# One more weight group split by transfers, and an earlier clamp, sine and cosine, in an eight-core LRU and mixture-of-experts layer

## The chip, the cores and the metric

The kernel runs on the 8 cores of one Trainium2 chip. Each core takes two of the 16 sequences (512 tokens of 128 features) and all weights; the cores exchange nothing. The metric is the device time in microseconds of the slowest core, the median of several runs. The profile is of one execution and shows the slowest of its cores, core 5, unless another core is named.

## The reference, cut to what matters

```python
xn  = layernorm(x)                                  # x: 16 x 256 x 128
out = x + lru(xn) + ffn(xn)
# lru: complex linear recurrence over time, per hidden channel
lam = exp(-exp(nu_log) + 1j*exp(theta_log))         # angle theta*t: sine and cosine
h_t = lam*h_(t-1) + (B_re + 1j*B_im)*gamma @ xn_t
lru = real(h @ C.T) + xn*D_skip
# ffn: 64 routed experts (best 8 of 4 best groups of 8), inner width 88, and a shared one of 176
expert_e = silu(xn @ Wg_e.T) * (xn @ Wu_e.T) @ Wd_e.T
ffn      = sum_e weight_e * expert_e + silu(xn @ Sg.T) * (xn @ Su.T) @ Sd.T
```

Every expert is computed for every token and weighted; the weight is zero for those not chosen.

## The kernel before, in words

**Units and groups.** The inner columns of all experts are cut into 44 units of 128 columns, four to a group: groups 0 to 10 are units 2 to 45. Units 0 and 1 are the shared expert. For each unit PE makes a gate product and an up product (weights against the turned tokens, 128x512 results in PSUM), ACT takes the silu of the gate, DVE multiplies the up product with the routing weights (`up`) and with the silu (`product`), and PE multiplies the result with the down weights, all units added in one bank `p_y`. The down product of a unit trails its gate by some units (`DOWN_TRAIL`), and the high part on ACT trails too (`HI_TRAIL`).

**Three passes.** Each factor is split into a high part, rounded to the matmul's format, and a low part, the remainder. `three_passes` (lines 1007 to 1011) issues high x high, low x high and high x low: three 128x512 matmuls per product. So weights and the units' results need both parts. For a unit ACT writes the high part (`hi`, line 663), and POOL (`lo`, line 523) or DVE (lines 921, 927) subtracts it.

**Two ways to split weights.** A group's weights are 128 x 1536 floats, 768 KB, in three blocks (gate, up, down): block b is kind b % 3 of group b // 3. Groups 0 to 3 come raw: SP loads them (lines 413 to 422) into a ring of four raw buffers, ACT copies each block with rounding (`block_hi`, line 621), POOL subtracts (`block_lo`, line 478). Group 0's down weights are used raw. Groups 4 to 10 (`SUMMED_GROUPS`) are split by transfers: `high_part` on POOL issues a transfer that rounds into the high part (line 485), `negate` on ACT writes its negative into the low part (line 639), and `low_part` on POOL waits for that and issues a transfer that adds the raw weights onto it (line 490). A gate product of a group's first unit waits for that group's adding transfer (`wait_block_lo`). The parts lie in a ring of five groups.

**The order of the work** is written out by hand; every engine runs its own list, and a waiting instruction holds all behind it on its engine. POOL: blocks 1, 3 and 4, then the products of the first five units (`pre_product`, line 507) around blocks 6 and 7, the rates of the LRU (`powers`), the low part of the LRU weights (`lru_lo`, line 494), and then a loop over units 5 to 44 that does in this order: `low_part` of `LOW_SLOT`, `high_part` of `HIGH_SLOT`, the unit's low part, the blocks of `SLOT_OF`, and one step of the LRU from `between`. ACT loops over all units: silu, early copies, high parts that are due, LRU moves, the blocks of `head` and `SLOT_OF`, `negate` of `NEGATE_SLOT`, one step of `recurrence`. A slot is the unit at which a step stands in these loops. With GU = 4, group i is negated at slot 4i - 6 and its adding transfer is issued at slot 4i - 7 of POOL's loop; group i's high transfer is issued at slot 4i - 12 from group 6 on, once the down product of the last unit of group i - 5 is done; group 4's at slot 5, group 5's at slot 9.

**Sine and cosine.** The LRU's angles are reduced on ACT and DVE, clamped on POOL (`clamp`, line 529, slot 15), and turned into sine (lines 675, 676, slot 18 of ACT) and cosine (line 682, slot 19); the drive tables follow at slot 20 (lines 689, 690), and POOL's first rotation waits for them at its slot 18.

Of the kernel before, what the change touches and what calls it, by code (L numbers as in the profile page):

```python
# [50 lines left out]
def after(eng, semaphore, steps, name):  # L51

    eng.wait_ge(semaphore, steps.index(name) + 1)


def build(nc, x_tok, x_feat, small, shared_down, lru_mats, routed, out):
# [3 lines left out]
    PG = E // NG  # L60
    R = P // E
    GROUPS, _, KINDS, GU, _ = routed.shape
    SC = shared_down.shape[1]
    SH = 48
# [16 lines left out]
    HI_TRAIL = ((16, 3), (U, 2))  # L81
    DOWN_TRAIL = ((7, 7), (10, 6), (11, 5), (12, 6), (13, 7), (14, 5), (15, 4), (40, 5), (U, 4))
    FULL_GROUPS = (0,)
    SUMMED_GROUPS = range(4, GROUPS)
    W_RING = 5
    RAW_RING = 4
    HALF_T = T // 2
    assert D == P and R * E == P and SUB * E <= 512

# [1 line left out]
    with ctx:  # L91
        def sb(name, shape, dt=F32):
            return ctx.enter_context(nc.sbuf_tensor(name, shape, dt))
# [40 lines left out]
        lru_w = [sb(f"lru_w_{h}", [P, 4, P], F32R) for h in ("hi", "lo")]  # L134
        raw_w = sb("raw_w", [P, RAW_RING, KINDS, W])
        w_parts = [sb(f"w_{h}", [P, W_RING, KINDS, W], F32R) for h in ("hi", "lo")]
# [19 lines left out]
        def col(k):  # L156
            return cols[:, k:k + 1]
# [86 lines left out]

        RAW_GROUPS = [i for i in range(GROUPS) if i not in SUMMED_GROUPS]

# [5 lines left out]
        def raw_block(b):  # L252
            i, kind = divmod(b, KINDS)
            return raw_w[:, RAW_GROUPS.index(i) % RAW_RING, kind, :]

        def group_parts(i, h):
            return w_parts[h][:, i % W_RING, :, :].rearrange("p k w -> p (k w)")

        def group_source(i):
            return routed[i].rearrange("p k c m -> p (k c m)")  # L260
# [24 lines left out]
        FULL = [u for u in range(U) if u < SC or (u - SC) // GU in FULL_GROUPS]  # L285
        SPLIT = [u for u in range(U) if u not in FULL]
        HEAD_BLOCKS = [0, 1, 3, 4, 6, 7]
        SLOT_OF = {9: 7, 10: 8, 5: 9, 8: 10, 11: 11}
        HIGH_SLOT = {5: 4, 9: 5} | {GU * i - 12: i for i in SUMMED_GROUPS[2:]}
        NEGATE_SLOT = {12: 4} | {GU * i - 6: i for i in SUMMED_GROUPS[1:]}  # L290
        LOW_SLOT = {10: 4} | {GU * i - 7: i for i in SUMMED_GROUPS[1:]}
        LATER_BLOCKS = sorted(SLOT_OF, key=SLOT_OF.get)
        BLOCK_ORDER = HEAD_BLOCKS + LATER_BLOCKS

# [4 lines left out]
        def slot_blocks(u):  # L299
            return [b for b in LATER_BLOCKS if SLOT_OF[b] == u]  # L300

# [3 lines left out]
        def wait_block_lo(eng, b):  # L305
            if b // KINDS in SUMMED_GROUPS:
                eng.wait_ge(low_summed[b // KINDS], 16)
            elif b == 0:
                eng.wait_ge(first_lo_ready, 1)
            else:  # L310
                eng.wait_ge(w_lo_ready, BLOCK_ORDER.index(b))
# [97 lines left out]
        def _(sp):  # L409
# [10 lines left out]
            sp.dma_start(raw_lru[:, :, :], lru_mats).then_inc(lru_loaded, 16)  # L420
            for i in RAW_GROUPS[2:RAW_RING]:
                sp.dma_start(raw_w[:, i, :, :].rearrange("p k w -> p (k w)"), group_source(i)).then_inc(raw_loaded[i], 16)
# [8 lines left out]
        def _(pool):  # L431
# [21 lines left out]
            def rates():  # L453
                pool.wait_ge(small_loaded, 16)
                pool.tensor_tensor(cols[:, NU:THETA + 1], col(BASE_E).to_broadcast([P, 2]),
                                   cols_in[:, NU_LOG:THETA_LOG + 1], ALU.pow).then_inc(rates_step, 1)
                after(pool, rates_step, RATES, "rates")
                pool.tensor_scalar(col(THETA_TURNS), col(THETA), 1 / (2 * PI), None, ALU.mult)
                pool.tensor_scalar(col(NEG_NU), col(NU), -1.0, None, ALU.mult)
                pool.tensor_scalar(col(NEG_2NU), col(NU), -2.0, None, ALU.mult).then_inc(rates_step, 1)  # L460

            def powers():
                after(pool, rates_step, RATES, "exponents")
                pool.tensor_tensor(cols[:, DECAY:E2 + 1], col(BASE_E).to_broadcast([P, 2]),
                                   cols[:, NEG_NU:NEG_2NU + 1], ALU.pow).then_inc(rates_step, 1)
# [9 lines left out]
            def block_lo(b):  # L475
                wait_block_hi(pool, b)
                wait_part_free(pool, b)
                pool.tensor_tensor(block_part(b, 1), raw_block(b), block_part(b, 0).bitcast(F32),  # L478
                                   ALU.subtract).then_inc(w_lo_ready, 1)

            def high_part(i):

                if i >= W_RING:
                    pool.wait_ge(y_done, last_unit(i - W_RING) + 1)
                pool.dma_start(group_parts(i, 0), group_source(i)).then_inc(high_loaded[i], 16)

            def low_part(i):

                pool.wait_ge(negated, i - SUMMED_GROUPS[0] + 1)
                pool.dma_start(group_parts(i, 1), group_source(i), accum_op=ALU.add).then_inc(low_summed[i], 16)  # L490

            def lru_lo():
                pool.wait_ge(lru_hi_ready, 1)
                pool.tensor_tensor(lru_w[1][:, :, :], raw_lru[:, :, :], lru_w[0][:, :, :].bitcast(F32),
                                   ALU.subtract).then_inc(lru_lo_ready, 1)
# [6 lines left out]
            def pre_product(u):  # L502

                pool.wait_ge(silu_ready, u + 1)
                pool.wait_ge(early_ready, u + 1)
                place = early_silus[u][0:rows(u), :]
                pool.tensor_tensor(place, place, early_ups[u][0:rows(u), :], ALU.mult).then_inc(pre_ready, 1)

            for b in HEAD_BLOCKS[1:4]:
                block_lo(b)  # L510
                if b == 1:
                    rates()
            for u in range(EARLY - 1):
                pre_product(u)
            for b in HEAD_BLOCKS[4:]:
                block_lo(b)
            pre_product(EARLY - 1)
            powers()
            lru_lo()

            def lo(u):
# [73 lines left out]
            def state_lo_im():  # L595
                state_lo(1)

            between = {10: gamma, 15: clamp, 18: re_cos, 20: im_sin, 22: im_cos, 23: re_sin, 24: in_re, 26: in_im,
                       29: out_re_cos, 30: out_im_sin, 32: h_re, 33: out_re_sin, 34: out_im_cos, 36: h_im, 37: state_lo_re,
                       40: state_lo_im}  # L600
            for u in range(EARLY, U - 1):
                if u in LOW_SLOT:
                    low_part(LOW_SLOT[u])
                if u in HIGH_SLOT:
                    high_part(HIGH_SLOT[u])
                if u in POOL_LO:
# [7 lines left out]
        def _(act):  # L614
            act.preload_act_table(ACT.Sigmoid)

            def block_hi(b):
                act.wait_ge(first_loaded[b] if b < KINDS else raw_loaded[b // KINDS],
                            16)
                wait_part_free(act, b)  # L620
                act.copy(block_part(b, 0), raw_block(b)).then_inc(w_hi_ready, 1)  # L621
# [14 lines left out]
            def negate(i):  # L636

                act.wait_ge(high_loaded[i], 16)
                act.activation(group_parts(i, 1), group_parts(i, 0).bitcast(F32), ACT.Copy, scale=-1.0).then_inc(  # L639
                    negated, 1)  # L640
# [83 lines left out]
            def state_hi_im():  # L724
                state_hi(1)

            recurrence = {6: weight_out, 8: angle, 9: turns, 10: whole_turns, 23: decay_table, 18: sine, 19: cosine,
                          20: drive_tables, 37: state_hi_re, 40: state_hi_im}
            DRIVE_OUT_SLOTS = [11, 14]

# [5 lines left out]
            for u in range(U):  # L736
# [8 lines left out]
                for b in head.get(u, []) + slot_blocks(u):  # L745
                    block_hi(b)
                if u in NEGATE_SLOT:
                    negate(NEGATE_SLOT[u])
                if u == 8:
# [454 lines left out]
```

## Time and profile before

| what | value |
|---|---|
| median of three runs | 114.67 us (114.44 to 115.14) |
| the profiled execution | 114.67 us, of which span of core 5: 112.9 us |
| spans of the eight cores | 111.9 to 112.9 us |
| granted TensorE clock | 0.998 to 1.000 on every core |
| PE busy | 107.9 us (96%), 461 matmuls |
| DVE, ACT, POOL busy | 86.2, 75.1, 84.4 us |
| transfers | 15.33 MB read, 139 GB/s on average |

The time lies 1.77 us above the span: what stands before the first and behind the last instruction. A matmul is shown from its start to its modelled end and overlaps the next, so the distance of two starts is the pace of PE, not the duration. Times on an engine's timeline are microseconds from the span's start; in brackets stands the idle time ahead of the instruction and what ended it.

### The profile page before, as it was taken

What the parts mean: (1) busy time and instruction counts of PE and PEld (TensorE: products, weight loads), DVE (VectorE), ACT (ScalarE), POOL (GpSimd) and SP (SyncE); (2) the same over time, 40 slices, a digit from 0 to 9 for tenths busy, and PEclk for the clock granted to TensorE, in tenths of its full rate; (3) what the DMA queues carried; (4) which work ended last, traced back from release to release, by engine and by line L of the source; (5) the groups of instructions that cost most, each with busy time, mean ns of one, the idle gap of its engine ahead of it and who ended that gap; (6) DMA issues with size and microseconds to landing.
All of it is one profiled execution on the core that took longest, in us unless ns stands there. A gap on an engine that the chain in (4) does not pass through costs nothing.

```text
span 112.9 us, 1540 instructions; the slowest of 8 cores (111.9 to 112.9 us)
## 1 busy us (share of the span) xinstructions
PE 107.9 (96%) x461; PEld 82.1 (73%) x461; DVE 86.2 (76%) x179; ACT 75.1 (67%) x131; POOL 84.4 (75%) x90
## 2 busy tenths in 40 slices
PE   5899999999999999999899999999999999999990
PEld 2277788466688687788688888887788888888890
DVE  0689994999499747582896986999596796776991
ACT  4059999399588588559978694694684845563520
POOL 4437799999724999987699899879999977444400
PEclk9999999999999999999999999999999999999999
DMA  2999991000862680999997989778971930000002
GB/s 86 123 324 290 332 314 65 0 0 6 277 187 94 100 179 8 255 170 185 277 208 168 246 168 253 150 157 168 248 145 17 192 72 0 0 0 0 0 6 93
DMA packets 4040, 15.69 MB, mean 139 GB/s; under 512 B 448, under 2 KB 1216, under 8 KB 4032
## 3 DMA queue, kind: packets, MB, share of 16 engines
q0 software_dynamic: 2016, 11.01, 44.3%
q1 hardware_dynamic: 2016, 4.58, 14.1%
q8 instruction: 4, 0.07, 0.2%
q14 instruction: 4, 0.03, 0.1%
HBM read 15.33 MB, written 0.26 MB: 138 GB/s over the span
## 4 chain that ended last, share of the span: by engine, by line
PE 72%; DMA 8%; POOL 8%; ACT 6%; DVE 2%; issue 2%; ACTq 0%
PE p_u L1011 7%; PE p_u L1009 7%; PE p_u L1010 7%; PE p_g L1009 7%; PE p_g L1011 6%; PE p_g L1010 6%; DMA w_hi<-routed 6%; PE p_y L1010 6%; PE p_y L1009 6%; PE p_y L1011 5%; PE p_y L1065 5%; POOL hid_lo L523 3%; DMA x_in<-x_tok 2%; POOL w_lo L478 2%; PE p_s L1011 2%
## 5 line engine op out<-in xcount | busy, mean ns | idle before, releaser
L523 POOL TENSOR_TENSOR hid_lo<-hid,hid_hi 128x512 fp32r<-128x512 f32 x22 | 31.7, 1472 | 9.1 <-ACT hid_hi L663 9.0
L651 ACT ACTIVATE p_g<-p_g 128x512 f32<-128x512 f32 x34 | 19.9, 586 | 21.5 <-PE p_g L1011 21.4
L812 DVE TENSOR_TENSOR up_w<-p_u,weight_T 128x512 f32<-128x512 f32 x41 | 28.0, 683 | 6.9 <-PE p_u L1011 5.3
L1009 PE MATMUL p_u<-x_hi,w_hi 128*128 128x512 f32 x43 | 17.1, 398 | 0.0
L1011 PE MATMUL p_u<-x_lo,w_hi 128*128 128x512 f32 x43 | 17.1, 397 | 0.0
L1010 PE MATMUL p_u<-x_hi,w_lo 128*128 128x512 f32 x43 | 17.0, 395 | 0.0
L921 DVE TENSOR_TENSOR hid_lo<-p_g,hid_hi 128x512 fp32r<-128x512 f32 x13 | 9.0, 690 | 9.9 <-ACT hid_hi L663 9.9
L1009 PE MATMUL p_g<-x_hi,w_hi 128*128 128x512 f32 x36 | 15.7, 437 | 0.4 <-DVE hid_lo L921 0.4
L663 ACT CAST hid_hi<-hid 128x512 fp32r<-128x512 f32 x26 | 15.8, 612 | 0.0
L1009 PE MATMUL p_y<-hid_hi,w_hi 128*128 128x512 f32 x38 | 15.2, 399 | 0.0
L1010 PE MATMUL p_y<-hid_hi,w_lo 128*128 128x512 f32 x38 | 15.1, 396 | 0.0
L1011 PE MATMUL p_y<-hid_lo,w_hi 128*128 128x512 f32 x38 | 14.9, 392 | 0.0
L1011 PE MATMUL p_g<-x_lo,w_hi 128*128 128x512 f32 x36 | 14.3, 396 | 0.0
L1010 PE MATMUL p_g<-x_hi,w_lo 128*128 128x512 f32 x36 | 14.2, 396 | 0.0
L827 DVE TENSOR_TENSOR hid<-p_g,up_w 128x512 f32<-128x512 f32 x20 | 13.8, 688 | 0.6
L478 POOL TENSOR_TENSOR w_lo<-raw_w,w_hi 128x512 fp32r<-128x512 f32 x10 | 12.8, 1293 | 1.1 <-ACT w_hi L621 1.1
L639 ACT ACTIVATE w_lo<-w_hi 128x1536 fp32r<-128x1536 f32 x7 | 10.5, 1494 | 2.4 <-DMA w_hi<-routed 2.4
L490 POOL DMA_DIRECT2D w_lo<-routed x7 | 6.7, 951 | 4.4 <-ACT w_lo L639 4.4
L1009 PEld LDWEIGHTS p_g<-x_hi,w_hi 128*128 128x128 f32 x36 | 6.8, 188 | 3.9 <-issue 1.5
L1011 PEld LDWEIGHTS p_u<-x_lo,w_hi 128*128 128x128 f32 x43 | 8.1, 189 | 2.0
L1010 PEld LDWEIGHTS p_u<-x_hi,w_lo 128*128 128x128 f32 x43 | 8.1, 188 | 2.0
L1009 PEld LDWEIGHTS p_u<-x_hi,w_hi 128*128 128x128 f32 x43 | 8.1, 188 | 1.9
(186 smaller groups left out, 209.6 us busy)
## 6 DMA issues: line engine op xcount, KB each, us to landing
w_hi<-routed POOLq DMA_DIRECT2D x7, 768.0 KB, 6.7
w_lo<-routed POOLq DMA_DIRECT2D x7, 768.0 KB, 9.1
raw_w<-routed SPq DMA_DIRECT2D x3, 768.0 KB, 10.1
raw_w<-routed SPq DMA_DIRECT2D x3, 256.0 KB, 5.7
x_in<-x_tok SPq DMA_DIRECT2D x2, 128.0 KB, 2.7
raw_lru<-lru_mats SPq DMA_DIRECT2D x1, 256.0 KB, 8.0
x_res<-x_feat SPq DMA_DIRECT2D x1, 256.0 KB, 11.6
y_feat<-early_up SPq DMA_DIRECT2D x2, 128.0 KB, 1.7
```

What stands on the lines that cost most here:

```text
L478: pool.tensor_tensor(block_part(b, 1), raw_block(b), block_part(b, 0).bitcast(F32), ALU.subtract).then_inc(w_lo_ready, 1)
L490: pool.dma_start(group_parts(i, 1), group_source(i), accum_op=ALU.add).then_inc(low_summed[i], 16)
L523: pool.tensor_tensor(hid_parts[1][:, u % RING, :], hid[:, u % RING, :], hid_parts[0][:, u % RING, :].bitcast(F32), ALU.subtract).then_inc( ...
L639: act.activation(group_parts(i, 1), group_parts(i, 0).bitcast(F32), ACT.Copy, scale=-1.0).then_inc(negated, 1)
L651: act.activation(early_silus[u][0:rows(u), :] if u < EARLY else gate, gate, ACT.Silu).then_inc(silu_ready, 1)
L663: act.copy(hid_parts[0][:, u % RING, :], hid_place(u)).then_inc(hi_ready, 1)
L812: dve.tensor_tensor(up_w[:, u % UP_RING, :], banks[UP_BANK[u]][:, :], weight_T[:, :], ALU.mult).then_inc(up_ready, 1)
L827: dve.tensor_tensor(hid_place(u), banks[GATE_BANK[u]][:, :], up_w[:, u % UP_RING, :], ALU.mult).then_inc(hid_ready, 1)
L921: dve.tensor_tensor(hid_parts[1][:, u % RING, :], hid_place(u), hid_parts[0][:, u % RING, :].bitcast(F32), ALU.subtract).then_inc(lo_dve, 1)
L1009: pe.matmul(out_, w_hi, m_hi, start=start, stop=False)
L1010: pe.matmul(out_, w_lo, m_hi, start=False, stop=False)
L1011: return pe.matmul(out_, w_hi, m_lo, start=False, stop=stop)
```

## The change

Group 3 joins the groups that are split by transfers, so only groups 0 to 2 come raw and the raw ring has three buffers. Its high transfer is issued by POOL ahead of the first pre-product, its negation stands at slot 7 of ACT, and its adding transfer is issued by POOL ahead of the LRU weights' low part. The three block copies of group 3 on ACT and its three subtractions on POOL go; of the blocks that are left, 5 moves from slot 9 to 7 and 8 from slot 10 to 9, on both engines. The slots of groups 4 to 10 stay. The clamp moves from slot 15 to 11 of POOL, the sine from 18 to 16 and the cosine from 19 to 17 of ACT.

```diff
--- before.py
+++ after.py
@@ -81,9 +81,9 @@
     HI_TRAIL = ((16, 3), (U, 2))
     DOWN_TRAIL = ((7, 7), (10, 6), (11, 5), (12, 6), (13, 7), (14, 5), (15, 4), (40, 5), (U, 4))
     FULL_GROUPS = (0,)
-    SUMMED_GROUPS = range(4, GROUPS)
+    SUMMED_GROUPS = range(3, GROUPS)
     W_RING = 5
-    RAW_RING = 4
+    RAW_RING = 3
     HALF_T = T // 2
     assert D == P and R * E == P and SUB * E <= 512
 
@@ -285,10 +285,10 @@
         FULL = [u for u in range(U) if u < SC or (u - SC) // GU in FULL_GROUPS]
         SPLIT = [u for u in range(U) if u not in FULL]
         HEAD_BLOCKS = [0, 1, 3, 4, 6, 7]
-        SLOT_OF = {9: 7, 10: 8, 5: 9, 8: 10, 11: 11}
-        HIGH_SLOT = {5: 4, 9: 5} | {GU * i - 12: i for i in SUMMED_GROUPS[2:]}
-        NEGATE_SLOT = {12: 4} | {GU * i - 6: i for i in SUMMED_GROUPS[1:]}
-        LOW_SLOT = {10: 4} | {GU * i - 7: i for i in SUMMED_GROUPS[1:]}
+        SLOT_OF = {5: 7, 8: 9}
+        HIGH_SLOT = {5: 4, 9: 5} | {GU * i - 12: i for i in SUMMED_GROUPS[3:]}
+        NEGATE_SLOT = {7: 3, 12: 4} | {GU * i - 6: i for i in SUMMED_GROUPS[2:]}
+        LOW_SLOT = {10: 4} | {GU * i - 7: i for i in SUMMED_GROUPS[2:]}
         LATER_BLOCKS = sorted(SLOT_OF, key=SLOT_OF.get)
         BLOCK_ORDER = HEAD_BLOCKS + LATER_BLOCKS
 
@@ -510,12 +510,14 @@
                 block_lo(b)
                 if b == 1:
                     rates()
+            high_part(3)
             for u in range(EARLY - 1):
                 pre_product(u)
             for b in HEAD_BLOCKS[4:]:
                 block_lo(b)
             pre_product(EARLY - 1)
             powers()
+            low_part(3)
             lru_lo()
 
             def lo(u):
@@ -595,7 +597,7 @@
             def state_lo_im():
                 state_lo(1)
 
-            between = {10: gamma, 15: clamp, 18: re_cos, 20: im_sin, 22: im_cos, 23: re_sin, 24: in_re, 26: in_im,
+            between = {10: gamma, 11: clamp, 18: re_cos, 20: im_sin, 22: im_cos, 23: re_sin, 24: in_re, 26: in_im,
                        29: out_re_cos, 30: out_im_sin, 32: h_re, 33: out_re_sin, 34: out_im_cos, 36: h_im, 37: state_lo_re,
                        40: state_lo_im}
             for u in range(EARLY, U - 1):
@@ -724,7 +726,7 @@
             def state_hi_im():
                 state_hi(1)
 
-            recurrence = {6: weight_out, 8: angle, 9: turns, 10: whole_turns, 23: decay_table, 18: sine, 19: cosine,
+            recurrence = {6: weight_out, 8: angle, 9: turns, 10: whole_turns, 23: decay_table, 16: sine, 17: cosine,
                           20: drive_tables, 37: state_hi_re, 40: state_hi_im}
             DRIVE_OUT_SLOTS = [11, 14]
 
```

## Rows read from the trace of the kernel before

**Rows 1.** Cores: span from first to last instruction, mean granted clock.

```profile
core 0: 112.5 us, clock 0.998
...
core 5: 112.9 us, clock 1.000
```

**Rows 2.** Timeline of PE, core 0: start us, duration us, engine, line, operation.

```profile
39.50 0.50 PE L1009 MATMUL p_y<-hid_hi,w_hi 128*128 128x512 f32 x1
...
54.16 0.40 PE L1011 MATMUL p_y<-hid_lo,w_hi 128*128 128x512 f32 x1
54.39 0.40 PE L1009 MATMUL p_g<-x_hi,w_hi 128*128 128x512 f32 x1
```

**Rows 3.** Timeline of PE, core 5.

```profile
37.00 0.40 PE L1009 MATMUL p_g<-x_hi,w_hi 128*128 128x512 f32 x1
...
39.30 0.50 PE L1009 MATMUL p_y<-hid_hi,w_hi 128*128 128x512 f32 x1
...
53.94 0.40 PE L1011 MATMUL p_y<-hid_lo,w_hi 128*128 128x512 f32 x1
54.70 0.47 PE L1009 MATMUL p_g<-x_hi,w_hi 128*128 128x512 f32 x1 [0.37 <-DVE hid_lo L921]
```

**Rows 4.** Timeline of POOL, core 5.

```profile
15.19 5.02 POOL L507 TENSOR_TENSOR hid<-hid,early_up 128x512 f32<-128x512 f32 x4
...
22.65 1.30 POOL L507 TENSOR_TENSOR hid<-hid,early_up 128x512 f32<-128x512 f32 x1
...
24.59 1.29 POOL L494 TENSOR_TENSOR lru_w_lo<-raw_lru,lru_w_hi 128x512 fp32r<-128x512 f32 x1
25.82 0.78 POOL L485 DMA_DIRECT2D w_hi<-routed  x1
...
35.44 0.92 POOL L490 DMA_DIRECT2D w_lo<-routed  x1 [3.74 <-ACT w_lo L639]
36.24 1.74 POOL L523 TENSOR_TENSOR hid_lo<-hid,hid_hi 128x512 fp32r<-128x512 f32 x1
37.96 1.28 POOL L478 TENSOR_TENSOR w_lo<-raw_w,w_hi 128x512 fp32r<-128x512 f32 x1
...
42.86 0.65 POOL L485 DMA_DIRECT2D w_hi<-routed  x1
...
44.76 0.94 POOL L490 DMA_DIRECT2D w_lo<-routed  x1
...
49.17 0.72 POOL L529 TENSOR_SCALAR angles<-angles 128x256 f32<-128x256 f32 x1
```

**Rows 5.** Timeline of ACT, core 5.

```profile
22.55 0.58 ACT L651 ACTIVATE p_g<-p_g 128x512 f32<-128x512 f32 x1 [1.91 <-PE p_g L1011]
...
33.64 1.49 ACT L639 ACTIVATE w_lo<-w_hi 128x1536 fp32r<-128x1536 f32 x1
...
35.55 0.61 ACT L663 CAST hid_hi<-hid 128x512 fp32r<-128x512 f32 x1
...
42.89 1.13 ACT L663 CAST hid_hi<-hid 128x512 fp32r<-128x512 f32 x2
...
49.30 1.49 ACT L639 ACTIVATE w_lo<-w_hi 128x1536 fp32r<-128x1536 f32 x1 [1.62 <-DMA w_hi<-routed]
50.70 0.40 ACT L675 ACTIVATE nsin_t<-angles 128x256 f32<-128x256 f32 x1
...
51.31 0.58 ACT L651 ACTIVATE p_s<-p_s 128x512 f32<-128x512 f32 x1
```

**Rows 6.** Timeline of DVE, core 5.

```profile
24.83 0.68 DVE L819 SCALAR_TENSOR_TENSOR hid<-hid,p_s 128x512 f32<-128x512 f32 x1
```

**Rows 7.** Line 485 (high transfer issued at 25.82 us): issue to landing.

```profile
DMA to landing us min/median/max: 5.9/5.9/5.9
```

**Rows 8.** Line 490 (adding transfer issued at 44.76 us): issue to landing.

```profile
DMA to landing us min/median/max: 8.6/8.6/8.6
```

**Rows 9.** Line 490 (adding transfer issued at 35.44 us): issue to landing.

```profile
DMA to landing us min/median/max: 7.5/7.5/7.5
```

## The prediction

> **What bounds the kernel now.** I read four views in this order. First the cores: the span of core 5, 112.9 us, is the largest, core 0 follows with 112.5 [rows 1]. Next the timeline of PE. From about 8 us to the last product PE issues its passes back to back; on core 0 two neighbours start 0.23 us apart [rows 2], and 9 passes at 0.233 us make 2.10 us. So only places where the step is longer can be won, and after the first 22 us I found two.
> *Gap 1.* Unit 14's gate starts at 37.00; six passes of unit 14 and three of the down product of unit 9 follow, so unit 10's down product is due at 37.00 + 2.10 = 39.10. It starts at 39.30, and its first pass is 0.10 longer than the others (0.50 for 0.40): 0.3 us [rows 3]. On core 0 the same pass is also 0.50 long [rows 2].
> *Gap 2.* On core 5 the pass at 53.94 should be followed at 54.17; unit 22's gate comes at 54.70 and is 0.07 longer: 0.6 us [rows 3]. Core 0 has none there: 54.16, then 54.39 [rows 2].
> Last the timelines of ACT and POOL, for the causes. Gap 1: POOL subtracts block 8 (group 2's down weights) from 37.96 for 1.28 us, to 39.24, and PE starts 0.06 later [rows 4]. Gap 2: PE waits for the low part of unit 18 on DVE, which waits for ACT; ACT stood idle 1.62 us until group 6's high transfer had landed at 49.30, negated it and ran the sine before the sigmoid of unit 19 at 51.31 [rows 5].
> The whole prize is thus 0.3 us on core 0 and 0.9 on core 5. A measurement of this kernel can tell about 1% (1.15 us) from no change.
>
> **The head: group 3's first transfer.** It is issued on POOL where the pre-products start, at 15.19 [rows 4]. Issuing holds POOL 0.78 us (group 4's at 25.82 [rows 4]), so all behind it moves by 0.78: the fifth pre-product from 22.65 + 1.30 = 23.95 to 24.73 [rows 4]. DVE takes it at 24.83 [rows 6]; the cover is 0.1 us, and a miss only moves DVE work that is ahead of its use. I cost it at nothing. The transfer alone takes 5.9 us to land (group 4's [rows 7]): 15.19 + 5.9 = 21.1.
> ACT copies block 5 where block 9 was and then negates group 3. ACT is free there from 22.55 - 1.91 = 20.64 [rows 5]; the negation starts at 21.1, takes 1.49 (as at 33.64 [rows 5]) and ends at 22.6, when the sigmoid of unit 8 is due at 22.55. Cost 0 to 0.1 us on ACT, none on PE. Later ACT loses three block copies for this. SP issues one load of 768 KB less, and nothing on SP waits behind it.
>
> **POOL, 24 to 32 us.** Group 3's adding transfer is issued before the LRU weights' low part, which began at 24.59: now at 25.37. It waits for the negation (22.6), so for nothing. It holds POOL 0.80 (from 35.44 to 36.24 [rows 4]). The LRU low part takes 25.82 - 24.59 = 1.23, so group 4's high transfer is issued at 25.37 + 0.80 + 1.23 = 27.40, not 25.82. Of block work POOL then has blocks 5 and 8, not 9, 10, 5, 8 and 11: three subtractions of 1.28 fewer [rows 4]. Block 8 is done before 32 us, so the wait that made gap 1 is gone. What is late next there is the low part of unit 10.
>
> **The new wait: group 4's high transfer behind group 3's adding one.** Before, group 4's high part had no neighbour: issued 25.82, landed 31.7, and ACT negated it at 33.64 without idling [rows 4, 5, 7]. Now it is issued 2.0 us behind an adding transfer on the same queue. The trace has no such pair. Its nearest is group 6's high (42.86) with group 5's adding transfer 1.9 us behind (44.76), which landed 8.6 us after its issue, at 53.36 [rows 4, 8]: the pair took 53.36 - 42.86 = 10.5 us. Bounds for group 4's landing L: below, not delayed at all, 27.40 + 5.9 = 33.3; above, strictly one after the other, the adding one alone 7.5 [rows 9] to 32.9, and then the 53.36 - 49.30 = 4.06 us that the pair's second took after its first [rows 5, 8]: 36.9. I take the pair, the nearest row: L = 25.37 + 10.5 = 35.9.
> The Trainium skill, page "DMA: Bandwidth & Descriptors", section "Two DMAs through the same engine are not ordered", says that descriptors of one queue on one engine start in order. The pair agrees, since the second landed 4.06 us after the first; by that rule alone L would lie near the upper bound. The same page, section "Anatomy of one DMA — SWDGE (gpsimd) path", gives a fixed 2.0 us and the bytes at 436 GB/s, an estimate of 3.8 us for 768 KB; the trace shows 5.9 and more. By it the negation would not wait at all.
> ACT arrives at that negation no later than the 33.64 of before and is held until L. Behind it stand the sigmoid of unit 13 and the high part of unit 10, and behind that POOL's low part of unit 10. In rows: POOL issues group 4's adding transfer 35.44 - 33.64 = 1.80 after the negation starts and reaches the low part 0.80 later, L + 2.60; ACT starts the high part of unit 10 at 35.55 - 33.64 = 1.91 after it and takes 0.61, L + 2.52, just in time [rows 4, 5]. A subtraction of 1.28 (block 8's, of the same shape) and 0.06 to PE give L + 3.94 = 39.84. Due: 39.10. Stall 0.74 plus the 0.10 of restart, in place of 0.30: **+0.54 us on each slow core**. The stall vanishes if L is under 35.2.
> Group 4's adding transfer goes out at 37.7 and lands 7.5 later at 45.2 [rows 9]. Unit 18's gate, its first use, lies 36 passes (units 14 to 17, the down products of units 9 to 12), 8.4 us, and gap 1 behind 37.00: 45.7, or 46.2 with the longer stall. I cost it at nothing; the cover is 0.5 to 1.0 us.
>
> **The middle: clamp, sine, cosine.** POOL took 42.86 - 37.96 = 4.90 us from the end of unit 10's low part to the issue of group 6's high transfer [rows 4]. Two block subtractions of 1.28 leave and the clamp enters with at most its 0.72 [rows 4]: 3.06 at most. So that transfer is issued at 39.78 + 3.06 = 42.84 or earlier, and lands at 49.3 or earlier. The clamp is done before 42.9; ACT comes to the sine after unit 14's high part, at 44.0 [rows 5], so the sine waits for nothing, and its two instructions, 51.31 - 50.70 = 0.61, fill time in which ACT waits for PE. At 49.3 ACT negates and goes to the sigmoid of unit 19 at 50.7, 0.6 before 51.31; the cosine no longer stands before the high part of unit 18 either, and PE comes 0.54 later. Gap 2 of 0.6 us is closed with about 0.5 us or more to spare: **-0.6 us on core 5, 0 on core 0**. If the cover fails, the sine's 0.61 returns on ACT two units earlier (rival D).
>
> **Sum, against the profiled execution.** Its 114.67 us are a span of 112.9 and 1.77 around it, and equal the median of the three runs. Core 5: 112.9 + 0.54 - 0.6 = 112.84. Core 0: 112.5 + 0.54 = 113.04, now the slowest. 113.04 + 1.77 = **114.8 us**, no change that can be measured.
>
> **Rivals.**
> *B, nothing queues (27%).* The high transfer overtakes or overlaps, L below 35.2. For it: transfers of one queue overlap somewhat, 10.5 us for a pair is less than 7.5 + 5.9 = 13.4. Against it: no second transfer in the trace landed close behind its first. Gap 1 goes: core 0 112.5 - 0.3 = 112.2, core 5 112.0, time 114.0. The skill's 3.8 us would lead here.
> *C, the negation waits too long; slower (16%).* One transfer strictly after the other, L = 36.9: unit 10's down product at 40.84, a stall of 1.74 + 0.10, against 0.30 before: +1.54. Core 0: 114.04, time 115.8. It decides from L of about 36.9; below that the loss stays within 1%. For it: the 4.06 us between the pair's landings, and every core's group 4 would be hit alike. Against: the pair as a whole was quicker. The skill's order rule would lead here.
> *D, the change does not close gap 2 (5%).* If the clamp comes later than 44.0 the sine holds ACT in slot 16 as the transfer did in slot 18. For it: POOL's order puts the clamp behind the held low part. Against: the 1.1 us from 42.9 to 44.0. Core 5: 112.9 + 0.54 = 113.44, time 115.2.
> *A, the forecast: 52%.*
>
> **Numbers.** 114.8 for A, its own range 114.3 to 115.3. The range 113.8 to 115.9 takes in B and the price of C, and leaves out the upper half of C and a little of B. Faster by over 1% (below 113.5) needs more than both gaps: 4%, a part of B. Slower by over 1% (above 115.8): half of C and a little of A and D, 12%. Within 1%: 84%.
>
> **What would show it.** ACT's negation of group 4 waits for the transfer until about 35.9; POOL issues that transfer at 27.4; unit 10's down product starts near 39.9 behind POOL's low part; no idle at 54 us on any core; sine near 44 us; the negation of group 3 ends before 22.7. I am wrong if PE has a new idle place elsewhere (unit 14's or 18's gate, waiting for an adding transfer), if group 4's high part lands before 35.2 on all cores, or if the tail after 106 us changes.

## The result: 0.7% slower in one comparison, 1.9% in another, and the profile after

| what | before | after |
|---|---|---|
| median in one comparison | 115.01 us (114.44 to 115.20, 5 runs) | 115.98 us (115.67 to 116.05, 5 runs) |
| ratio, 95% interval | | 1.0072 (1.0044 to 1.0099) |
| a later comparison (its run stands below) | 115.23 us | 117.92 us, ratio 1.0193 (1.0140 to 1.0247) |
| profiled execution, its longest span | 114.67, 112.9 us | 116.0, 114.2 us |
| PE, DVE, ACT, POOL busy (core 5 before, core 6 after) | 107.9, 86.2, 75.1, 84.4 us | 108.9, 88.5, 75.1, 81.6 us |
| read from memory | 15.33 MB | 16.12 MB |

Medians are of all executions, but ratios leave out the slow ones (one die longer at a lower clock, or a time over 1.5% above the fastest), so 117.92, with two such among its six, lies above what 1.0193 gives.

The cores of the kernel after (span, mean granted clock), answering to [rows 1]:

```profile
core 0: 113.2 us, clock 0.997
...
core 2: 113.5 us, clock 1.000
...
core 4: 113.6 us, clock 1.000
core 5: 112.1 us, clock 1.000
core 6: 114.2 us, clock 0.985
```

The spans were between 111.9 and 112.9 us and now lie between 112.1 and 114.2. The slowest core, core 6, is late from its head. PE's first products came late there, and the stretches of its first microseconds (us, busy time and count of PE, PEld, DVE, ACT and POOL, granted clock, share of the DMA engines, GB/s) show a clock that no other core had there; at 12 us it was back at 1.00:

```profile
8.00:10.00 2.00, 2.00 (x9) 1.55 (x7) 1.69 (x4) 1.35 (x4) 0.96 (x1) 0.50 0.81 280
10.00:12.00 2.00, 2.00 (x12) 1.87 (x12) 0.93 (x3) 1.20 (x3) 0.25 (x1) 0.74 1.05 301
```

POOL's first transfer of group 3 goes out at 17.50 us on core 6 and at 14.85 to 15.38 on the others: its head costs it 2.1 to 2.7 us. The split is not needed for that: core 2 shows the same stretch, 0.50 from 8 to 10 us, in the run of the sines alone below. Cores 2 and 4 went through the head at a clock of 1.00 and show what the change did. First POOL on core 2 (start, duration, engine, line, operation), answering to [rows 4]:

```profile
15.19 0.78 POOL L485 DMA_DIRECT2D w_hi<-routed  x1
...
25.38 0.94 POOL L490 DMA_DIRECT2D w_lo<-routed  x1
...
27.28 0.89 POOL L485 DMA_DIRECT2D w_hi<-routed  x1
...
38.35 0.89 POOL L490 DMA_DIRECT2D w_lo<-routed  x1 [6.64 <-ACT w_lo L641]
39.16 1.38 POOL L525 TENSOR_TENSOR hid_lo<-hid,hid_hi 128x512 fp32r<-128x512 f32 x1
```

Group 3's high transfer goes out at 15.19, its adding transfer at 25.38, and group 4's high transfer 1.90 us behind that. POOL then has nothing to do for 6.64 us (3.74 before [rows 4]), because ACT's negation of group 4 is late. ACT on core 2, answering to [rows 5]:

```profile
20.56 1.49 ACT L641 ACTIVATE w_lo<-w_hi 128x1536 fp32r<-128x1536 f32 x1
...
36.56 1.49 ACT L641 ACTIVATE w_lo<-w_hi 128x1536 fp32r<-128x1536 f32 x1 [3.12 <-DMA w_hi<-routed]
...
38.47 0.60 ACT L665 CAST hid_hi<-hid 128x512 fp32r<-128x512 f32 x1
...
45.29 0.41 ACT L677 ACTIVATE nsin_t<-angles 128x256 f32<-128x256 f32 x1
```

The negation of group 3 ended at 22.05 without a wait. That of group 4 stood 3.12 us in front of its transfer; before it started at 33.64 with no wait [rows 5]. From issue to landing that transfer (line 485, core 2) took, against 5.9 alone [rows 7]:

```profile
DMA to landing us min/median/max: 9.3/9.3/9.3
```

What PE on core 2 made of it, answering to [rows 2, 3]:

```profile
38.89 0.39 PE L1013 MATMUL p_y<-hid_lo,w_hi 128*128 128x512 f32 x1
40.69 0.47 PE L1011 MATMUL p_y<-hid_hi,w_hi 128*128 128x512 f32 x1 [1.41 <-POOL hid_lo L525]
```

Unit 10's down product was due at 38.89 + 0.23 = 39.12 and came at 40.69, behind POOL's low part: 1.57 us, and 0.08 more on the step to its second pass. Summed like that, unit 10's place cost 1.14 us on core 0, 0.64 on core 1, 1.65 on core 2, 0.97 on core 3, 1.57 on core 4, 0.90 on core 7 and nothing on cores 5 and 6. Core 5 is the proof from the other side. Its negation:

```profile
35.00 1.49 ACT L641 ACTIVATE w_lo<-w_hi 128x1536 fp32r<-128x1536 f32 x1 [1.49 <-DMA w_hi<-routed]
```

It waits too, but only to 35.00; PE has no idle place after 30 us, and the span is 112.1, 0.8 less than before [rows 1]. So one number, the landing L of group 4's high part, decides between winning and losing about 1%. Core 7 has a second place, at unit 22's gate:

```profile
54.11 0.40 PE L1013 MATMUL p_y<-hid_lo,w_hi 128*128 128x512 f32 x1
54.82 0.50 PE L1011 MATMUL p_g<-x_hi,w_hi 128*128 128x512 f32 x1 [0.32 <-DMA w_lo<-routed]
```

It stands where gap 2 stood on core 5 [rows 3], but what ended it is another thing: group 5's adding transfer, not DVE's low part.

In all five executions the slowest span was 113.9 to 114.2 us, and in the four others it was on core 2, 0, 4 and 0, at a clock of 0.997 to 1.000, so a head like core 6's (0.985) did not make those. In the profiled one the stall alone would have given core 4's 113.6 us. Which core is late changes; that some core is late does not.

### The profile page after: what moved, and what is told of

It reads as the page before. It is cut to its first block, busy times and chain, and to the rows that moved or that the text cites. A ratio compares the mean times of both kernels' runs of the same rounds, so it can differ in the third digit from the quotient of the medians.

```text
span 114.2 us, 1536 instructions; the slowest of 8 cores (112.1 to 114.2 us)
## 1 busy us (share of the span) xinstructions
PE 108.9 (95%) x461; PEld 83.6 (73%) x461; DVE 88.5 (78%) x179; ACT 75.1 (66%) x129; POOL 81.6 (71%) x89
## 3 DMA queue, kind: packets, MB, share of 16 engines
HBM read 16.12 MB, written 0.26 MB: 143 GB/s over the span
## 4 chain that ended last, share of the span: by engine, by line
PE 91%; DMA 3%; POOL 1%; DVE 1%; SPq 0%; issue 0%
PE p_u L1013 9%; PE p_u L1011 9%; PE p_u L1012 9%; PE p_g L1011 8%; PE p_g L1013 8%; PE p_g L1012 8%; PE p_y L1012 8%; PE p_y L1011 8%; PE p_y L1013 8%; PE p_y L1067 5%; DMA x_in<-x_tok 3%; PE p_s L1013 2%; PE p_s L1011 2%; PE p_s L1012 2%; PE p_s L1109 1%; POOL rstd L448 1%
## 5 line engine op out<-in xcount | busy, mean ns | idle before, releaser
L525 POOL TENSOR_TENSOR hid_lo<-hid,hid_hi 128x512 fp32r<-128x512 f32 x22 | 30.1, 1404 | 8.3 <-ACT hid_hi L665 8.3
L641 ACT ACTIVATE w_lo<-w_hi 128x1536 fp32r<-128x1536 f32 x8 | 11.9, 1492 | 2.7 <-DMA w_hi<-routed 2.7
L490 POOL DMA_DIRECT2D w_lo<-routed x8 | 7.3, 906 | 6.6 <-ACT w_lo L641 6.6
L478 POOL TENSOR_TENSOR w_lo<-raw_w,w_hi 128x512 fp32r<-128x512 f32 x7 | 9.3, 1344 | 2.6 <-ACT w_hi L623 2.6
L829 DVE TENSOR_TENSOR p_g<-p_g,up_w 128x512 f32<-128x512 f32 x13 | 9.1, 699 | 0.4
## 6 DMA issues: line engine op xcount, KB each, us to landing
x_res<-x_feat SPq DMA_DIRECT2D x1, 256.0 KB, 10.6
```

The source lines that it names most:

```text
L525: pool.tensor_tensor(hid_parts[1][:, u % RING, :], hid[:, u % RING, :], hid_parts[0][:, u % RING, :].bitcast(F32), ALU.subtract).then_inc( ...
L829: dve.tensor_tensor(hid_place(u), banks[GATE_BANK[u]][:, :], up_w[:, u % UP_RING, :], ALU.mult).then_inc(hid_ready, 1)
```

## The experiments

Q in the expectations is the theory of the prediction: the loss is the wait for group 4's high transfer, which is late because group 3's adding transfer stands ahead of it in POOL's queue. Each rival is told in the expectation that it belongs to. Ratios are against the kernel before, in the same comparison. The first four ran on one chip, the next four on a second, the last three on a third.

**Group 4's high transfer ahead of group 3's adding one** (changed kernel, in POOL's head):

```diff
-        HIGH_SLOT = {5: 4, 9: 5} | {GU * i - 12: i for i in SUMMED_GROUPS[3:]}
+        HIGH_SLOT = {9: 5} | {GU * i - 12: i for i in SUMMED_GROUPS[3:]}
...
+            high_part(4)
             low_part(3)
             lru_lo()
```

> The changed kernel with one edit: group 4's high transfer is issued on POOL ahead of group 3's adding transfer, not behind it. Theory Q (group 4's high transfer is late only because it queues behind the adding transfer of group 3): it is issued near 25.4 us, lands within 6.5 us, by 32; the negation of group 4 no longer idles (1.5 to 3.1 us in the changed kernel), unit 10's down product starts on time on every core, and the time falls by 0.8 to 1.6 us against the changed kernel, to 0.1 to 0.7 us below the kernel before. Rival T (the one transfer more is too much traffic for this stretch, in any order): the lateness only moves: group 3's adding transfer then lands after 37 us, unit 14's gate waits 0.5 us or more, and the time stays near that of the changed kernel.

Measured: 114.04 us, ratio 0.9919 (0.9893 to 0.9944). POOL of core 2 issues the same transfers in the other order:

```profile
25.55 0.62 POOL L485 DMA_DIRECT2D w_hi<-routed  x1
26.17 0.94 POOL L490 DMA_DIRECT2D w_lo<-routed  x1
```

ACT's negation of group 4 there stands without a wait:

```profile
33.48 1.49 ACT L642 ACTIVATE w_lo<-w_hi 128x1536 fp32r<-128x1536 f32 x1
```

And on PE unit 10's down product follows its neighbour in 0.22 us:

```profile
39.04 0.39 PE L1014 MATMUL p_y<-hid_lo,w_hi 128*128 128x512 f32 x1
39.26 0.39 PE L1012 MATMUL p_y<-hid_hi,w_hi 128*128 128x512 f32 x1
```

PE has no idle place after 30 us on any core. The same work and the same bytes, one swap in a queue, and a ratio above 1 becomes one below it: Q holds, T falls. The gain was larger than expected, 0.98 us under the kernel before where 0.1 to 0.7 was expected. The adding transfer is now the late one (on core 2 10.6 us after its issue, at 36.8), and unit 14's gate, its first user, comes at 37.16.

**The split alone** (changed kernel; clamp, sine and cosine back at 15, 18 and 19):

```diff
-            between = {10: gamma, 11: clamp, ...
+            between = {10: gamma, 15: clamp, ...
-            recurrence = {..., 16: sine, 17: cosine,
+            recurrence = {..., 18: sine, 19: cosine,
```

> The changed kernel with clamp, sine and cosine put back at units 15, 18 and 19, so the split of group 3 by transfers alone. Theory Q: the negation of group 4 waits as in the changed kernel and unit 10's down product is 0.5 to 1.6 us late; on top of it gap 2 (unit 22's gate) may come back on cores whose negation of group 6 waits over 1.3 us. Time equal to the changed kernel or up to 0.6 us above it. Rival S (the moved sine and cosine cost the time, by standing before the silu of units 17 and 18): the time falls to that of the kernel before or under it, and no stall of unit 10's down product over 0.3 us.

Measured: 117.55 us, ratio 1.0226 (1.0196 to 1.0257). The stall at unit 10 was there on every core, 0.75 to 2.2 us. So S falls. The loss is larger than Q allowed; whether the sines' place or the chip made the difference was open, and the same kernel was run again below.

**The sines alone** (kernel before with clamp 11, sine 16 and cosine 17):

```diff
-            between = {10: gamma, 15: clamp, ...
+            between = {10: gamma, 11: clamp, ...
-            recurrence = {..., 18: sine, 19: cosine,
+            recurrence = {..., 16: sine, 17: cosine,
```

> The kernel before with clamp, sine and cosine at units 11, 16 and 17, so the second part of the change alone. Theory Q: gap 1 stays at 0.3 us on every core, gap 2 is gone or smaller on every core, the time is 0 to 0.6 us below the kernel before. Rival S: the time is 0.3 us or more above the kernel before, with PE waiting between 40 and 50 us.

Measured: 114.95 us, ratio 0.9997 (0.9974 to 1.0020). Gap 2 was gone, gap 1 stayed (0.19 + 0.11 on every core), and each core had a new gap of 0.28 + 0.10 at unit 12's down product. On core 0 the cause stands on POOL, whose list puts the clamp ahead of unit 12's low part:

```profile
43.06 0.40 POOL L529 TENSOR_SCALAR angles<-angles 128x256 f32<-128x256 f32 x1
...
44.09 1.32 POOL L523 TENSOR_TENSOR hid_lo<-hid,hid_hi 128x512 fp32r<-128x512 f32 x1
```

PE starts unit 12's down product right behind that, at 45.47, where it was due at 45.18:

```profile
44.95 0.39 PE L1011 MATMUL p_u<-x_lo,w_hi 128*128 128x512 f32 x1
45.47 0.50 PE L1009 MATMUL p_y<-hid_hi,w_hi 128*128 128x512 f32 x1
```

By itself this part of the change won one gap and opened another, which no theory had expected: Q holds, S falls.

**Group 4 negated one unit later** (changed kernel; ACT's negation at slot 13, POOL's adding transfer at 11):

```diff
-        NEGATE_SLOT = {7: 3, 12: 4} | ...
-        LOW_SLOT = {10: 4} | ...
+        NEGATE_SLOT = {7: 3, 13: 4} | ...
+        LOW_SLOT = {11: 4} | ...
```

> The changed kernel with the negation of group 4 at slot 13 of ACT, not 12, and its adding transfer at slot 11 of POOL, not 10, so that the high and low parts of unit 10 stand ahead of them. The transfers of groups 3 and 4 go out in the same order. Theory Q (what hurts is the order in which ACT and POOL wait, with the late transfer ahead of unit 10's parts): the transfer lands as late as in the changed kernel (35 to 36.6 us), but unit 10's down product is on time on every core; group 4's adding transfer goes out 1 to 1.5 us later, at 38.5 to 39.5, and lands at 45.5 to 47, so unit 18's gate (due 45.6) may wait 0 to 1 us. Time between 1.2 us below and equal to the changed kernel. Rival P (unit 10's down product is late because POOL is late for reasons of its own, the two transfers more to issue): the down product stays 0.5 us or more late.

Measured: 115.10 us, ratio 1.0019 (0.9995 to 1.0042). Unit 10's down product came in time on every core, though the negation still waited up to 2.3 us. On three cores unit 18's gate then waited for group 4's adding transfer, most on core 0 (here with unit 10's down product ahead of it):

```profile
38.98 0.39 PE L1011 MATMUL p_y<-hid_hi,w_hi 128*128 128x512 f32 x1
...
46.51 0.50 PE L1011 MATMUL p_g<-x_hi,w_hi 128*128 128x512 f32 x1 [1.06 <-DMA w_lo<-routed]
```

The landings of group 4's high transfer, 34.4 to 37.1 us, spread wider than expected, and core 3 lost 0.47 us at unit 22's gate. The wait on ACT hurts PE only through what stands behind it; with other work behind it the loss moves to the next user. Q holds, P falls.

**The changed kernel again, and the split alone again,** on one chip, since the first two measurements of them could not be set side by side.

> The changed kernel itself, beside the split alone on one chip. The first measurements gave 116.0 us for it and 117.6 for the split alone, in different calls. Theory L (the two differ by how late group 4's high transfer lands on the chip at hand, not by the sine): here it lies within 0.5 us of the split alone, at 116 to 118. Theory S2 (the earlier clamp, sine and cosine save 1.5 us as long as group 4 is late): 115.6 to 116.4, at least 1 us below the split alone.

> The split alone (clamp, sine and cosine at units 15, 18 and 19), once more. Theory L: within 0.5 us of the changed kernel beside it. Theory S2: 117 us or more and at least 1 us above the changed kernel, with granted clock below 0.99 on its slowest core and PE idle 1.8 us or more ahead of unit 10's down product.

Measured: the changed kernel 117.92 us, 1.0193 (1.0140 to 1.0247); the split alone 116.95 us, 1.0151 (1.0105 to 1.0197). The order of the two is reversed and the intervals overlap, so S2 falls: while group 4 is late the sines' place is worth nothing that shows. Theory L's figure, within 0.5 us of each other, is just met by the ratios (0.48 us) and missed by the medians (0.97). What both share is a late landing, up to 37.55 us, here ACT's negation on core 2 of the split alone:

```profile
37.54 1.49 ACT L641 ACTIVATE w_lo<-w_hi 128x1536 fp32r<-128x1536 f32 x1 [4.13 <-DMA w_hi<-routed]
```

PE there, at unit 10's down product:

```profile
41.67 0.47 PE L1011 MATMUL p_y<-hid_hi,w_hi 128*128 128x512 f32 x1 [2.42 <-POOL hid_lo L525]
```

In the changed kernel's run core 1 lost more than its idle time. Its stretches:

```profile
40.00:42.00 2.00, 0.62 (x3) 0.56 (x4) 1.29 (x3) 2.00 (x4) 1.83 (x4) 1.00 0.83 89
42.00:44.00 2.00, 2.00 (x7) 1.57 (x6) 0.00 (x0) 1.12 (x2) 2.00 (x4) 0.58 0.98 194
44.00:46.00 2.00, 2.00 (x6) 1.55 (x6) 1.06 (x2) 0.63 (x3) 1.89 (x3) 0.57 0.70 132
46.00:48.00 2.00, 2.00 (x10) 1.60 (x9) 1.49 (x3) 2.00 (x5) 1.64 (x2) 1.00 1.03 255
```

PE's rows there:

```profile
41.38 0.47 PE L1011 MATMUL p_y<-hid_hi,w_hi 128*128 128x512 f32 x1 [1.92 <-POOL hid_lo L525]
...
42.43 0.63 PE L1012 MATMUL p_g<-x_hi,w_lo 128*128 128x512 f32 x1
42.86 0.63 PE L1013 MATMUL p_g<-x_lo,w_hi 128*128 128x512 f32 x1
```

PE had stood idle for 1.92 us and run four passes when the granted clock fell to 0.58 in the mean of that stretch, close to the lower of its two levels (1.2 GHz is 0.50). Passes stood 0.43 us apart instead of 0.233; eight steps later it was back. The place cost 2.07 + 0.07 us of idle and about 1.5 us of slow passes, 3.64 in all. Core 0 of the same run idled 2.16 us and kept its clock. In the first run of the split alone core 0 lost its clock in the same way behind 1.89 us of idle, and cores 1 and 5 kept theirs behind 2.05 and 2.00.

Most of the distance between 1.0072 and the larger losses goes with such a clock. Of the ten executions behind 1.0193 and 1.0151, six have a slowest core with a mean clock of 0.985 and took 117.2 to 118.2 us; the other four took 116.3 to 116.7. Of the six only the profiled one shows where the clock was lost.

**The split alone with group 4's high transfer first** (both edits above together):

> The split alone with group 4's high transfer issued ahead of group 3's adding one; it differs from the run with that order and the earlier sine (114.04 us, no idle place of PE after 30 us) by clamp, sine and cosine at units 15, 18 and 19. Theory Q (the order of the two transfers carries the loss): 113.9 to 114.5 us, no idle at unit 10's down product, idle at unit 22's gate at most 0.3 us. Theory S2 (the place of the sine is worth 1.5 us in itself): 115 us or more, with PE idle between 44 and 56 us.

Measured: 114.25 us, ratio 0.9915 (0.9881 to 0.9949), no idle place of PE. The split alone beside it, on the same chip, has 1.0151: the swap is all that differs. Without the earlier sines the gain is the same as with them. Q holds, S2 falls.

**Fewer bytes ahead of it** (changed kernel; group 3's adding transfer cut to its first third):

```diff
-                pool.dma_start(group_parts(i, 1), group_source(i), accum_op=ALU.add)...
+                part = W if i == 3 else KINDS * W
+                pool.dma_start(group_parts(i, 1)[:, 0:part], group_source(i)[:, 0:part], accum_op=ALU.add)...
```

> The changed kernel with group 3's adding transfer cut to its first third, 256 of 768 KB (the low parts of group 3's up and down weights are left without the added weights). Everything is issued in the same order and at the same times. Theory Q: group 4's high transfer still goes out near 27.3 us, but lands about 3 us earlier (two thirds of the 4.5 us for which the adding transfer keeps the queue), near 32 to 33.5, the negation of group 4 waits under 0.3 us, unit 10's down product is on time on every core, and the time is 113.9 to 114.5 us. Rival I (it is late because it is issued 1.5 us later than before, whatever stands ahead of it): the landing stays at 35 us or later and the stall stays.

Measured: 114.09 us, ratio 0.9913 (0.9887 to 0.9939). Group 4's high transfer is issued when it was, but lands after 6.9 us on core 2, not 9.3 (6.2 to 7.6 over the cores). POOL's issue:

```profile
27.30 0.85 POOL L485 DMA_DIRECT2D w_hi<-routed  x1
```

ACT's negation behind it:

```profile
34.24 1.49 ACT L642 ACTIVATE w_lo<-w_hi 128x1536 fp32r<-128x1536 f32 x1 [0.82 <-DMA w_hi<-routed]
```

Unit 10's down product was in time on all cores. The order stayed, the issue stayed, two thirds of the bytes ahead went, and more than half of the delay went with them: Q holds, I falls. Two sizes of the expectation missed. The landing came at 33.2 to 35.0 us, after 6.9 us on average where the changed kernel on the same chip took 9.0: 2.1 us earlier, not 3, and no row shows the 4.5 us from which the 3 were worked out. The negation waited mostly 0.7 to 1.0 us, not under 0.3: with nothing near it, in the kernel before, the transfer took 4.6 to 5.9 us. The Trainium skill, page "DMA: Bandwidth & Descriptors", section "Two DMAs through the same engine are not ordered", says that the descriptors of one queue on one engine start in order but are pipelined. This run and the swap above agree: the transfer behind waits, and the one ahead is slowed as well (on one chip 6.2 us on average with the adding one 0.62 us behind it, 5.0 in the run of the sines alone). The Trainium skill, same page, section "Anatomy of one DMA — SWDGE (gpsimd) path", makes 3.8 us of 768 KB, an estimate; the quickest group 4 transfer of all runs took 4.5 us, and the measurements decide.

Two things stay open. No run put the two transfers on different queues, so whether the queue itself or the DMA engines behind it make the second one wait is not shown (on core 2 of the changed kernel the share of the DMA engines was 0.96 to 1.09 from 28 to 36 us). And group 5's high transfer goes out 2.5 us behind group 4's (29.79 on core 2) and shares that stretch; no run held it back.

**Is the split needed for the gain?** In the kernel before, block 8 moved one slot ahead, then block 11 as well (`11: 9`), beside the swapped version once more.

```diff
-        SLOT_OF = {9: 7, 10: 8, 5: 9, 8: 10, 11: 11}
+        SLOT_OF = {9: 7, 10: 8, 5: 9, 8: 9, 11: 11}
```

> The kernel before with one edit: block 8 (group 2's down weights) is split at slot 9, not 10; group 3 stays raw. POOL stands idle 3.7 us there, so its subtraction of 1.3 us fits. Theory W (what can be won is the wait for block 8 and what follows from POOL being 1.3 us ahead; the split of group 3 by transfers is not needed for it): gap 1 of 0.3 us goes, group 6's high transfer goes out 1.3 us earlier, near 41.6, gap 2 goes, and the time is 114.0 to 114.5 us, within 0.3 us of the changed kernel with group 4's high transfer first. Rival X (POOL needs the three subtractions of group 3 taken away): the time stays within 0.4 us of the kernel before.

> The kernel before with blocks 8 and 11 both split at slot 9, so that POOL's whole idle stretch is filled and group 6's high transfer goes out about 2.5 us earlier than in the kernel before. Theory W: as with block 8 alone, 113.9 to 114.4 us; the second block adds 0.2 us at most, since no idle place of PE is left. A loss (115 us or more) would show ACT's three copies in one slot holding the silu of units 10 and 11.

> The changed kernel with group 4's high transfer first, once more, beside the two edits of the kernel before. Theory W: 113.9 to 114.4 us and 0.991 to 0.995 of the kernel before, equal to them within 0.3 us. Rival X: at least 0.4 us below them.

Measured: block 8 alone 114.22 us, 0.9931 (0.9912 to 0.9951); both blocks 115.31 us, 1.0016 (0.9998 to 1.0034); the swapped version again 114.20 us, 0.9936 (0.9910 to 0.9962). One number in the kernel before wins what the best version of the change wins: W holds, X falls. Gap 1 was gone on every core, and since POOL was free earlier, group 6's high transfer went out earlier as well (core 0: 41.60 us for 43.06), which left of gap 2 0.3 us on core 3. With both blocks at slot 9 the expected cause was wrong. PE waited 0.70 us near 35 us on every core, but for DVE, not for ACT. DVE of core 2 with block 8 alone:

```profile
32.48 2.36 DVE L927 TENSOR_TENSOR hid_lo<-hid,hid_hi 128x512 fp32r<-128x512 f32 x3
```

POOL of core 2 with both blocks:

```profile
30.61 3.81 POOL L478 TENSOR_TENSOR w_lo<-raw_w,w_hi 128x512 fp32r<-128x512 f32 x3
```

DVE of core 2 with both:

```profile
32.56 3.61 DVE L927 TENSOR_TENSOR hid_lo<-hid,hid_hi 128x512 fp32r<-128x512 f32 x3
```

And PE:

```profile
34.20 0.40 PE L1011 MATMUL p_u<-x_lo,w_hi 128*128 128x512 f32 x1
35.12 0.47 PE L1009 MATMUL p_y<-hid_hi,w_hi 128*128 128x512 f32 x1 [0.53 <-DVE hid_lo L927]
```

The same three subtractions take DVE 1.88 us in the kernel before, where POOL has ended by then, 2.36 when POOL subtracts for the first 0.6 us of them, and 3.61 when POOL subtracts to 34.4. The Trainium skill, page "SBUF — State Buffer", section "Who interferes with whom", names the pair of ports that DVE and GpSimd share; the three durations agree. A second place followed at 39.1 to 39.6 us, at the next down product that waits for DVE's low part (on core 2 it ends at 39.52, and PE starts at 39.58): 0.3 us on every core. The two together are the whole of what the second block lost, about 1 us.

## Why the prediction was right in its mechanism and short in its size

- *What bounds the kernel.* Held. PE's pace stayed 0.233 us, and behind the head each core's span follows from PE's idle places. Removing both gaps gave 114.04 to 114.25 us, as rival B's sum of 114.0 had it. One more place of 0.1 us, near 47 us on every core of the kernel before, was overlooked; it went with gap 1.
- *The head.* Held. Group 3's high transfer was issued at 15.19 and its negation ended at 22.05 on core 2, before 22.7; on core 4 it waited 0.80 us for its transfer and ended at 23.05. PE lost nothing by it.
- *POOL, 24 to 32 us.* Held: 25.38 and 27.28 us against 25.37 and 27.40. Gap 1's cause went: no core waits for block 8.
- *The new wait.* The chain is the one that was forecast, link by link: transfer, negation, POOL's adding issue, unit 10's low part, its down product. **Its size is the step that failed.** L was taken as 35.9 for every core, from one pair on one core that took 10.5 us. In the profiled execution L lay between 35.00 and 36.56 (core 6, late from its head, left out), the pair taking 9.5 us on core 5 and 11.2 on core 2. That spread stood in the trace of the kernel before: over its eight cores the same pair took 9.7 to 11.2 us, and most on core 4:

```profile
42.59 0.65 POOL L485 DMA_DIRECT2D w_hi<-routed  x1
...
44.50 0.94 POOL L490 DMA_DIRECT2D w_lo<-routed  x1
```

From issue to landing the adding transfer (line 490, core 4) took:

```profile
DMA to landing us min/median/max: 9.3/9.3/9.3
```

That pair took 44.50 + 9.3 - 42.59 = 11.2 us. With it L would have been 36.6, and by the prediction's own steps the stall 1.44 + 0.10 in place of 0.30, so +1.24 us. Group 4's high transfer alone took 4.6 to 5.9 us over those cores; the 5.9 that the prediction calls the least ("5.9 and more") was the most.

From L to the down product it took 4.13 us on core 2, not 3.94: the subtraction 1.38 for 1.28, PE 0.15 behind it for 0.06. So the term "+0.54 us on each slow core" was 1.65 - 0.30 = **+1.35** on core 2 and 1.57 - 0.30 = +1.27 on core 4. Core 0, for which the sum was made, had L = 36.04 and a span of 113.2, for 113.04 forecast. The sum was right for a middling core; the time is that of the latest of eight, which ended at 113.9 to 114.2 in every execution, 0.9 to 1.2 us more. With the 1.8 around the span that is the whole of the difference between 114.8 and 115.98. In the profiled execution 0.6 of it is luck, core 6's late head: core 4's 113.6 would have made 115.4. The median lies 0.08 above the range, and 1.0072 of the 114.67 that the prediction started from, 115.5, lies in it.

- *Group 4's adding transfer, unit 18's gate.* Held in the changed kernel, since the stall at unit 10 delayed the gate as well. The cover was real but thin: with the negation one slot later it was gone, and the gate waited 1.06 us.
- *The middle.* Held on core 5: sine without a wait at 43.77 (45.29 on core 2, where ACT was late), no idle at 54 us, span 112.1, so -0.8 us. "No idle at 54 us on any core" did not hold: core 7 lost 0.59 there, to an adding transfer that no step had priced. And the credit of 0.6 us was core 5's alone, which was not among the late cores, so it gave the kernel nothing. That the moved sines earned it is not shown either: with the two transfers swapped gap 2 was gone at the old slots too.
- *Rivals.* C had the right mechanism and was given too little: on cores 2 and 4 L came within 0.4 us of its 36.9. Its price of +1.54 was no upper end: L reached 37.55 later, and on two cores the clock fell behind the idle time. B held on core 5 only, D nowhere.

The verdict at 1% hangs on the comparison: 1.0072 in one, 1.0193 in another. Both show the same stall; in the second it was longer (up to 2.4 us) and core 1 lost clock behind it. Why the pair lands later on some cores and in some executions than in others, and whether the chip has a part in it, stays open: no run varied it by itself.

## What to carry to other kernels

Treat transfers issued on one queue like an engine's list: put first the one whose user comes first, and price each behind the bytes ahead of it, not by its duration alone. Where eight cores each draw a landing time and the slowest counts, read the landing on all eight and work with the latest, not with that of one core: here 11.2 us instead of 10.5. And before work is moved to another resource to close a gap, try the idle stretch next to it: one slot number in the kernel before won the same 0.7%.

## What the hardware showed unexpectedly

- The same 768 KB transfer landed 4.5 to 7.8 us after its issue with nothing queued ahead, 6.2 to 7.6 behind an adding transfer of 256 KB, and 7.1 to 10.3 behind one of 768 KB.
- Behind 1.92 us without matmuls the granted clock fell to 0.58 on one core, and behind 1.89 us to 0.50 on one core of another run, each time for about eight passes; behind 2.16 us on another core of the first run, and behind 2.42 us in a third run, it did not.
- Three subtractions on DVE took 1.88, 2.36 or 3.61 us, by how long POOL subtracted beside them.
